# A decoder's dense part, expert choice and expert sums: new one-hot tables, a second table of sums, a normalization on ScalarE, scores taken earlier

## The diff under test

In the dense head VectorE makes only minus mean times inverse root, and ScalarE writes the second normalization as scale and bias. 14 of the 16 score matmuls are issued in the drain of the second attention, the last two in the choice. The one-hot tables are laid out with the sequence innermost and made by one VectorE instruction for each value of the digit, 16 of them multiplying by the token's number in the same instruction; GpSimd's multiplication and the two halves are gone. Experts with odd numbers add into a second table of sums, cleared in the memory stage; an expert then waits for the one two before it. There are 5 gather buffers. At the end the two tables are loaded, added on VectorE, and the final normalization is applied on ScalarE.

```diff
         sums_d = nc.dram_tensor("choice_sums", (NB * S, C), F32, kind="Internal").ap()
+        odd_sums_d = nc.dram_tensor("choice_odd_sums", (NB * S, C), F32, kind="Internal").ap()
         moe_rows = nc.dram_tensor("moe_rows", (NB * S, C), F32, kind="Internal").ap()
...
                     values(w - 1, 1, 1)
+                if w == NB:
+                    e.wait_ge(A.nat_free, AB.nat_free + 8 * NB)
+                    token_scores(e, range(NG - 2))
+                if w == NB + GB:
+                    token_scores(e, range(NG - 2, NG - 1))
...
+        def token_scores(e, groups):
...
+            for G in groups:
+                e.wait_ge(emptied("renew", G), empties("renew", G) + 1)
+                for j in range(2 * G, 2 * G + 2):
+                    ins = e.matmul(ps[:, 0, 0:2 * S], gate_pad[:, NB // 2 - 1 - j:NB // 2 - 1 - j + P],
+                                   x_T[:, 2 * j:2 * j + 2, :], start=j == 0, stop=j == NB // 2 - 1)
+            return ins
...
         sM = sb("mem_s", [P, 2, GB, S], scope=y_scope)
+        zeros = sb("mem_zeros", [P, 1, C], scope=y_scope)
         y_scope.close()
+        zeros_in, zeros_out = signal("zeros_made"), signal("odd_sums_cleared")
         a1_early.close()
...
             x1_early_sync(e)
+            e.wait_ge(zeros_in, 1)
+            for G in range(NG):
+                e.dma_start(tokens_of(odd_sums_d, G), zeros[:, :, :].broadcast_to([P, GB, C])).then_inc(zeros_out, 16)
             e.dma_start(w1, D["w1_T"]).then_inc(L.moe1, 16)
...
         def memory_gpsimd(e):
+            e.memset(zeros[:, :, :], 0.0).then_inc(zeros_in, 1)
             x1_gpsimd(e, early="tables")
...
         def memory_left(e):
+            e.wait_ge(zeros_out, 16 * NG)
             e.wait_ge(xT_free, RENEWED["mem"] + NG)
...
                     "hot_hi1 hot_used routed xg_turned xT gate_up g wide h2 down y_out gathered0 gathered1 "
-                    "gathered2 gathered3 scattered0 scattered1 scattered2 scattered3 y_in0 y_in1 y_in2 y_in3 scaled shift mixed "
+                    "gathered2 gathered3 scattered0 scattered1 scattered2 scattered3 y_in0 y_in1 y_in2 y_in3 scaled shift n2_shift mixed "
                     "rows_out0 rows_out1 rows_out2")
...
         fin_shift = sb("fin_shift", [P, NB], scope=m_scope)
+        moe_shift = sb("moe_shift", [P, NB], scope=m_scope)
         m_scope.close()
...
                 if k >= 2:
-                    G = k - 2
-                    if G >= 3:
-                        e.wait_ge(rows_out[G % 3], 16 * (G // 3))
-                        e.wait_ge(M.t2, G - 2)
-                    normalize(e, AT2[G], G, lambda i: hB[:, G % 3, i, :],
-                              lambda i: n2_t[:, G % 3, i, :]).then_inc(M.n2, 1)
+                    g = group(k - 2)
+                    e.wait_ge(N.rstd, AT2[k - 2] + 1)
+                    e.scalar_tensor_tensor(moe_shift[:, g], mv[:, g, 0], -1.0, rstd[:, g], ALU.mult,
+                                           ALU.mult).then_inc(M.n2_shift, 1)
                 if k + 1 < NG:
...
                     e.wait_ge(M.prod, G + 1)
+                    if G >= 3:
+                        e.wait_ge(M.n2, G - 2)
                     e.tensor_tensor(hB[:, G % 3, :, :], bank4(2 + s), x_tok[:, group(G), :], ALU.add)
...
             for k in range(NG + 2):
+                if k >= 2:
+                    G = k - 2
+                    e.wait_ge(M.n2_shift, G + 1)
+                    if G >= 3:
+                        e.wait_ge(rows_out[G % 3], 16 * (G // 3))
+                        e.wait_ge(M.t2, G - 2)
+                    for i in range(GB):
+                        b = G * GB + i
+                        ins = e.activation(n2_t[:, G % 3, i, :], hB[:, G % 3, i, :], ACT.Identity,
+                                           scale=rstd[:, b:b + 1], bias=moe_shift[:, b:b + 1])
+                    ins.then_inc(M.n2, 1)
                 if k < NG:
...
-        Z = signals("choice", "chain answered edge pool exp counted count_in half steps hot_hi hot_lo hot_tok "
+        Z = signals("choice", "chain answered edge pool exp counted count_in half steps hot "
                     "idx rsum xg_turned xT w_full w gate_up g h "
-                    "down y gathered0 gathered1 gathered2 gathered3 added sum_back")
-        c_gathered = [Z.gathered0, Z.gathered1, Z.gathered2, Z.gathered3]
+                    "down y gathered0 gathered1 gathered2 gathered3 gathered4 even_added odd_added summed shift")
+        c_gathered = [Z.gathered0, Z.gathered1, Z.gathered2, Z.gathered3, Z.gathered4]
+        c_added = [Z.even_added, Z.odd_added]
         z_scope = ExitStack()
...
         NC = I1 // P
-        NXG, NY = 4, 2
+        NXG, NY = 5, 2
         idx_i = sb("ch_token", [P, NE1 * TILES], I32, scope=z_scope)
...
         per_e = sb("ch_per_expert", [P, NE1], scope=zr_scope)
-        rk_i = sb("ch_rank_i", [P, 2, NB, NE1], I32, scope=zr_scope)
-        rk = sb("ch_rank", [P, 2, NB * NE1], F16, scope=zr_scope)
-        tok16 = sb("ch_tok16", [P, NB // 2], F16, scope=zr_scope)
-        c_hotL = sb("ch_hotL", [P, NB * NE1, LO], F16, scope=zr_scope)
-        c_hotH = sb("ch_hotH", [P, NB * NE1, HI], F16, scope=zr_scope)
+        rk_i = sb("ch_rank_i", [P, 2, NE1, NB], I32, scope=zr_scope)
+        rk = sb("ch_rank", [P, 2, NE1, NB], F16, scope=zr_scope)
+        tok16 = sb("ch_tok16", [P, NE1, 2, HB], F16, scope=zr_scope)
+        c_hotL = sb("ch_hotL", [P, NE1, LO, NB], F16, scope=zr_scope)
+        c_hotH = sb("ch_hotH", [P, NE1, HI, NB], F16, scope=zr_scope)
         c_inv = sb("ch_inv", [P, 4, 2, HI], scope=zr_scope)
...
         wS = sb("ch_w", [P, NE1, TILES], scope=z_scope)
+        z_shift = sb("ch_shift", [P, NB], scope=z_scope)
         z_scope.close()
...
         def select_tensor(e):
-            e.wait_ge(L.later, LATER)
-            for j in range(JR):
-                ins = e.matmul(ps[:, 0, 0:TW], gate_pad[:, JR - 1 - j:JR - 1 - j + P],
-                               x_T[:, BJ * j:BJ * (j + 1), :], start=j == 0, stop=j == JR - 1)
-            ins.then_inc(Z.answered, 1)
+            token_scores(e, range(NG - 1, NG)).then_inc(Z.answered, 1)
             e.wait_ge(Z.chain, ASKS[PEAKS])
...
             ins.then_inc(Z.answered, 1)
+            e.wait_ge(Z.hot, 1)
             for hf in range(2):
-                e.wait_ge(Z.hot_tok, hf + 1)
-                e.wait_ge(Z.hot_lo, hf + 1)
                 for q in range(NE1 // EH):
...
                     for b in range(HB):
-                        r = (hf * HB + b) * NE1 + q * EH
-                        ins = e.matmul(ps[:, 6, c0:c0 + EH * HI], c_hotL[:, r:r + EH, :].rearrange("p e i -> p (e i)"),
-                                       c_hotH[:, r:r + EH, :].rearrange("p e i -> p (e i)"),
+                        es, at = slice(q * EH, (q + 1) * EH), hf * HB + b
+                        ins = e.matmul(ps[:, 6, c0:c0 + EH * HI], c_hotL[:, es, :, at].rearrange("p e i -> p (e i)"),
+                                       c_hotH[:, es, :, at].rearrange("p e i -> p (e i)"),
                                        start=b == 0, stop=b == HB - 1)
...
             rank_T = ps[:, 5, 0:BJ * P].rearrange("p (h e j) -> p j h e", h=BJ, j=JR)
-            r0 = rk_i[:, 0, :, :].rearrange("p (j h) e -> p j h e", h=BJ)
-            fl0, fl1 = [rk_i[:, i, :, :].rearrange("p b e -> p (b e)") for i in range(2)]
+            r0 = rk_i[:, 0, :, :].rearrange("p e (j h) -> p j h e", h=BJ)
+            fl0, fl1 = [rk_i[:, i, :, :] for i in range(2)]
             e.wait_ge(Z.answered, RANKS_T)
...
             chain(e.tensor_single_scalar(fl0, fl0, LO - 1, ALU.bitwise_and))
-            e.tensor_copy(rk[:, 1, :], fl1)
-            chain(e.tensor_copy(rk[:, 0, :], fl0))
-            n = HB * NE1
-            for hf in range(2):
-                w = slice(hf * n, (hf + 1) * n)
-                e.tensor_tensor(c_hotH[:, w, :], iota16[:, 0:HI].unsqueeze(1).broadcast_to([P, n, HI]),
-                                rk[:, 1, w].unsqueeze(2).broadcast_to([P, n, HI]), ALU.is_equal).then_inc(Z.hot_hi, 1)
-                e.tensor_tensor(c_hotL[:, w, :], iota16[:, 0:LO].unsqueeze(1).broadcast_to([P, n, LO]),
-                                rk[:, 0, w].unsqueeze(2).broadcast_to([P, n, LO]), ALU.is_equal).then_inc(Z.hot_lo, 1)
+            e.tensor_copy(rk[:, 1, :, :], fl1)
+            chain(e.tensor_copy(rk[:, 0, :, :], fl0))
+            e.wait_ge(Z.pool, 4)
+            for i in range(HI):
+                e.scalar_tensor_tensor(c_hotH[:, :, i, :], rk[:, 1, :, :], float(i),
+                                       tok16[:, :, :, :].rearrange("p e f b -> p e (f b)"), ALU.is_equal, ALU.mult)
+            for i in range(LO):
+                ins = e.tensor_single_scalar(c_hotL[:, :, i, :], rk[:, 0, :, :], float(i), ALU.is_equal)
+            ins.then_inc(Z.hot, 1)
             part = ps[:, 6, 0:4 * EH * HI].rearrange("p (q f e i) -> p f q e i", q=2, f=2, e=EH)
...
```

(42 more changed lines are left out.)

## What the kernel has to compute

```python
def _L0_ffn_ref(...):                    # first mixture, dense head
    h = x + einsum('bsh,oh->bso', _layer_norm(x, ln1_g, ln1_b), attn_w)
    t = _layer_norm(h, ln2_g, ln2_b).reshape(-1, H)
    logits = einsum('th,eh->te', t, gate_w)
    ...
def _L1_ffn_ref(x, Wg, W1, W2, W3):      # expert choice: each of 8 experts takes its 512 best tokens
    scores = (x_flat @ Wg.T).T
    top_vals, token_idx = jax.lax.top_k(scores, capacity)
    token_w = jax.nn.softmax(top_vals, axis=-1)
    xg = x_flat[token_idx]
    h = jax.nn.silu(einsum('eic,ehc->eih', xg, W1)) * einsum('eic,ehc->eih', xg, W3)
    y = einsum('eih,ech->eic', h, W2) * token_w[..., None]
    out = zeros_like(x_flat).at[token_idx.reshape(-1)].add(y.reshape(-1, c))
x = _layernorm(x + _L1_ffn_ref(x, ...))
```

## Where the time went without the edit

| | |
|---|---|
| time before, median of 3 runs | 1325.78 us (1323.86 to 1329.84) |
| profiled execution: its own time, its span | 1328.18 us, 1326.4 us |
| busy: TensorE matmul, VectorE | 993.1 us, 749.5 us |
| busy: GpSimd, ScalarE | 620.1 us, 576.3 us |
| mean granted TensorE clock | 0.842 |

### Profiler output for the unedited kernel

The page is one execution under the profiler, slowest core; times in us unless marked ns, Lnnn a source line. Parts: engine busy times, 40 slices in busy tenths (PEclk is TensorE's granted clock), DMA queues, the critical chain, the costliest instruction groups (busy, mean ns, idle before and its releaser), DMA issues. The chain is left out here.

```text
span 1326.4 us, 32802 instructions
## 1 busy us (share of the span) xinstructions
PE 993.1 (75%) x12748; PEld 810.5 (61%) x12748; DVE 749.5 (57%) x2060; ACT 576.3 (43%) x1141; POOL 620.1 (47%) x809
## 2 busy tenths in 40 slices
PE   8956887878757369999963879999999964119730
PEld 4433556666546159999962868888888853115420
DVE  3656689888677843333337744556565534752215
ACT  2334445555322047777748224554555550005310
POOL 0004365655433247777645534455565220066863
PEclk9987899999865569999985869999999986558765
DMA  9102100000001001111133200011100010002324
GB/s 389 51 1 86 49 26 25 25 25 2 2 16 48 1 21 49 47 47 48 47 73 112 105 23 7 22 41 41 41 26 19 19 34 16 0 12 38 44 28 132
DMA packets 42360, 61.01 MB, mean 46 GB/s; under 512 B 5330, under 2 KB 34517, under 8 KB 40801
## 3 DMA queue, kind: packets, MB, share of 16 engines
q1 hardware_dynamic: 31968, 45.78, 10.0%
q0 software_dynamic: 10240, 13.12, 4.7%
HBM read 44.21 MB, written 15.20 MB: 45 GB/s over the span
## 5 line engine op out<-in xcount | busy, mean ns | idle before, releaser
L989 DVE TENSOR_REDUCE x_peak<-ps 128x4 f32<-128x308 f32 x256 | 110.6, 473 | 118.4 <-PE ps L872 118.2
L697 POOL TENSOR_TENSOR x_d<-x_r,x_m 128x648 f32<-128x648 f32 x64 | 106.0, 1657 | 85.0 <-DVE x_m L560 85.0
L870 PE MATMUL ps<-x_kB,x_qT 32*128 32x256 f32 x512 | 131.3, 436 | 1.4 <-issue 0.8
L896 PE MATMUL ps<-x_qT,x_kB 32*128 32x128 f32 (+1 forms) x1280 | 125.3, 316 | 0.1
L1746 DVE TENSOR_TENSOR tile_h<-tile_g,ps 128x512 f32<-128x512 f32 x72 | 49.5, 688 | 120.5 <-PE ps L1692 120.5
L149 POOL TENSOR_SCALAR veps<-mv 128x4 f32<-128x4 f32 x64 | 16.9, 264 | 215.1 <-DVE mv L144 215.0
L1104 ACT ACTIVATE x_pT<-ps 128x512 f32<-128x512 f32 x128 | 76.3, 597 | 68.7 <-PE ps L893 68.2
L896 PEld LDWEIGHTS ps<-x_qT,x_kB 32*128 32x128 f32 (+1 forms) x1280 | 96.8, 187 | 2.5 <-issue 2.5
L648 ACT ACTIVATE x_pT<-ps 128x768 f32<-128x768 f32 x64 | 51.9, 811 | 102.0 <-PE ps L494 101.9
L1773 POOL DMA_INDIRECT moe_y<-tile_y,rt_dst x72 | 73.1, 1015 | 47.4 <-issue 30.9
L1759 POOL DMA_INDIRECT tile_x<-moe_rows,rt_src x72 | 70.5, 979 | 27.4 <-issue 21.0
(11 more groups left out here) (357 smaller groups left out, 2674.1 us busy)
## 6 DMA issues: line engine op xcount, KB each, us to landing
x_ctx<-ctx_win SPq DMA_DIRECT2D x8, 768.0 KB, 4.2
x_ctx<-ctx_rep SPq DMA_DIRECT2D x8, 720.0 KB, 4.1
moe_y<-moe_y SPq DMA_DIRECT2D x16, 256.0 KB, 3.7
expert_w<-w_T SPq DMA_DIRECT2D x3, 1024.0 KB, 11.2
x_T_sb<-x_T SPq DMA_DIRECT2D x2, 1024.0 KB, 7.8
x_tok_sb<-x_tok SPq DMA_DIRECT2D x1, 2048.0 KB, 14.1
expert_w<-gate_T SPq DMA_DIRECT2D x1, 2048.0 KB, 20.7
expert_w<-up_T SPq DMA_DIRECT2D x1, 2048.0 KB, 24.8
```

What stands on the lines that cost most here:

```text
L697: e.tensor_tensor(c_d[:, u % 2, :, :, 0:WIN], windows(u), c_m[:, u % 2, :].unsqueeze(1).unsqueeze(3).broadcast_to([P, 3, 8, WIN]), ALU.sub ...
L870: e.matmul(to[:, :, 0:64].rearrange("p j (t k) -> p j t k", t=2), q_g, first, start=True, stop=True)
L896: e.matmul(ps[0:rows_T, 2 + g, at * S:(at + 1) * S], keys_of(a_kB[:, G % 2, i, :], g, T), a_qT[32 * g:32 * g + 32, G % 2, i * S:(i + 1) * ...
L989: e.tensor_reduce(a_peak[:, b % 2, g, 4 * att:4 * att + 4], ps[:, QUERY_BANKS[u % 3], 0:4 * SK].rearrange("p (j k) -> p j k", j=4), AX.X, ...
```

## Timing with the edit

The edit saved 1.6% of the run time.

The changed kernel takes 1305.53 us, median of 4 runs (1301.47 to 1309.80), beside 1325.67 us for the kernel before on the same chip. The ratio is 0.9844, 95% interval 0.9804 to 0.9884: faster by 15 to 26 us (1.2 to 2.0%). The profiled execution took 1309.8 us. The experiments ran beside the kernel before at medians of 1330.98 and 1330.34 us, so their times are compared by ratios, and sizes of a few microseconds are read from stretches of one trace.

What follows compares the result with a forecast made beforehand. The prediction took VectorE to pace the dense part, the choice to be serial and GpSimd to set the experts' end. Its terms, 3 + 6.5 + 5.5 + 9 - 1 = 23 us saved, gave 1303 us, range 1294 to 1314.

Steps and rivals of the forecast that it cites:

- Experts: Expert stretch: two tables remove GpSimd's landing waits and a fifth buffer puts gathers before the first scatter; 9 us saved.
- Dense head: Dense part: ScalarE takes VectorE's second normalization, 8.9 us, VectorE keeps a small shift per group; 3 us saved.
- the deduction for ScalarE: Dense part: the longer road over ScalarE returns some of the saving, as TensorE alternates transposes with waits for ScalarE.
- Scores: Choice: score matmuls except two of sixteen move into the drain; 7.5 us less, of which the drain may take 1 back.
- One-hot tables: Choice, 22.0 us before: VectorE's comparisons estimated at 12 us, then about 4 us for TensorE's 64 products; 5 to 6 saved.
- The end: Closing normalization: VectorE loses a normalize but gains an add, so it stays; 1 us more for ScalarE at the very end.
- the way that the forecast named to 1333 us: Dense part stalls 2 us a group behind ScalarE, strided tables cost their saving, scores hold up the drain; slower 0.04.

## Afterwards

### Why the prediction was right, and where its terms were off

The kernel became faster by 15 to 26 us (1305.5 us, ratio 0.9844), and the forecast was 1303 us, a gain of 23. **The main cause is the experts' stretch.** GpSimd's indirect DMAs set the time there, and the change took its waits away: from the first gather to the last scatter 100.2 us instead of 111.2. Before, GpSimd waited 4.8 us for the first result and three times 2.4 us for the adds of the expert right before to land; after, no gap is longer than 0.31 us. With all experts adding into one table again, five buffers kept, that stretch took 108.8 us and had four such landing waits; with four buffers instead of five, two tables kept, it took 103.8 and had only the wait for the first result. So the second table gives most, and the fifth buffer fills the wait for the first result. The next cause is the dense head, 6.0 us.

- Experts, forecast 9 us: the mechanism was right, the stretch fell by 11.0. Of that 2.6 us were given back at the end (below).
- Dense head, forecast 3 us, because the longer road over ScalarE would return some of what VectorE saves: it gave 6.0, and putting the normalization back on VectorE cost 5.9 again. The step that failed is the deduction for ScalarE. VectorE's next sum needs TensorE's product, which is computed from the first normalization; the second delays it only because ScalarE's slices, and TensorE's transposes of them, stand ahead of it in these engines' order. In the middle of the loop the product was done 3.1 to 4.6 us before VectorE took it up in the kernel before, and 1.7 to 2.9 us after, so the delay went into this slack. VectorE's period fell from 6.27 to 5.32 us, by the normalization less the shift. Only at the last group did the longer road cost something: VectorE's last sum waited 0.4 us for TensorE, and from it to the logits' copy 9.9 us passed instead of 9.2.
- Scores, forecast 6.5 us net, 7.5 saved and at most 1 lost in the drain: the stretch from the last read of the query peaks to the copy of the scores fell by 1.4 us, and this is the term that was wrong. 12 of the matmuls were issued ahead of an output product that VectorE was waiting for, and in the trace the product came only behind them, 5.3 us later than before. With all score matmuls put back behind the drain, the stretch took 44.8 us against 43.4 in the changed kernel; with the early ones issued behind the drain's own products it took 36.8.
- One-hot tables, forecast 5.5 us: 4.1. VectorE was faster than assumed (9.8 us, not 12). The products were slower: 8.1 us for 64, not 4, at 126 ns each where the kernel before showed 59 at the same granted clock of 0.50. The tables' new order makes both operands strided, with steps of 64 bytes. The Trainium skill, in "SBUF — State Buffer" under "Door 1: The DMA port swizzle", says that each access that crosses to a new 16-byte line pays a penalty. The doubling agrees with that. But with only the low table, the weights, made contiguous the products still took 7.2 us, so if strides do it, it is mostly the moving operand's, which no run isolated.
- The end, forecast 1 us lost for ScalarE's last group: 2.6 us lost, for another cause. The last scatter landed after 5.97 us instead of 3.29, while the first table's loads, issued 4 us before it, kept the DMA engines full (share 1.01 against 0.43). From that landing to the end it took 27.9 us, against 28.0 before, so the second loads, the add and ScalarE's normalization cost nothing. That the loads delay the scatter is read from the traces, in which the last expert's scatter ahead of the loads landed after 3.60 us and the three behind their start after 5.7 to 6.3; it was not tried without the loads.

The forecast total came out well partly by luck, because errors cancel: the dense head and the experts gave 5.0 us more than forecast, the scores, the tables and the end 8.1 us less, and stretches that the change hardly touches took 1.4 us back: 23 + 5.0 - 8.1 - 1.4 is, but for rounding, the 18.4 us by which the profiled span fell. Of the way that the forecast named to 1333 us, two parts came true in part, the scores that hold up the drain and the strided tables that slow TensorE; the third, a dense part that stalls behind ScalarE, did not.

### What to carry to other kernels

Work moved into a drain is free only in the gaps of its engine's order: put it behind the product that another engine is waiting for, and look at what stands next in the queue, not at how idle the engine is on average. Work moved from the engine that sets a loop's pace to another one costs next to nothing as long as what the pace-setter waits for still arrives before it is needed: measure that slack first (here 3.1 to 4.6 us, of which 1.7 to 2.9 were left). Where serial accumulating DMAs set the end, a second accumulator table removes the waits between neighbours, but look at when the loads of one table start: here the last adds into the other landed later beside them, which these traces show and no run isolates. When a view names a releaser, check that it had not long been done: three of the four landing waits with one table stood under VectorE's name.

### What the runs showed of the hardware that was not expected

- One VectorE comparison of 128x256 16-bit values, written at steps of 512 bytes, took 640 ns (20.5 us for 32); written in runs of 32 neighbours it took 136 ns (4.35 us for 32). That is 4.7 times, with only the destination's order changed.
- The 128x128 by 64-column 16-bit product went from 59 ns to 126 ns with both operands read at a step of 32 elements, and to 113 ns (7.2 us for 64) with the weights contiguous, at the same granted clock of 0.50.
- In the changed kernel an accumulating scatter of 128 rows landed 3.2 to 3.5 us after the start of its issue for experts 4 to 6, and after 5.7 to 6.3 us for the last three scatters, issued while 2 MB of plain loads ran (share of the DMA engines 1.01 from 1274 us to the last landing).
